# Relation weights mixed inside the edge-placing stage, one evacuation per placing batch, and every fiftieth tile of three gather sums fetched row by row

**Trace summary.** One profiled execution on the slowest core, in us unless ns is written; L12 is line 12 of the kernel. 1 busy time (PEld: TensorE's weight loads), 2 busy tenths in 40 slices (PEclk: granted clock), 3 DMA queues, 4 the chain that ended last, 5 costly groups with the idle time before them and its releaser, 6 DMA issues. The chain is left out here.

```text
span 11658.2 us, 188785 instructions
## 1 busy us (share of the span) xinstructions
PE 7414.7 (64%) x38181; PEld 5349.9 (46%) x38181; DVE 5987.8 (51%) x20923; ACT 3135.3 (27%) x10551; POOL 6563.5 (56%) x6930
## 2 busy tenths in 40 slices
PE   5444435555675555577787566666466666788888
PEld 3222214333333333333333455555455555687877
DVE  5555544333433333455544455555455555677777
ACT  2111110000020000000000344444234444577777
POOL 3666666666426666566665555554455555366664
PEclk5555557666786666677767555566556666899999
DMA  3222223111251111111111111111111111211111
GB/s 97 71 67 72 71 69 80 47 46 46 72 199 45 46 47 47 47 46 46 46 46 45 41 44 42 43 43 38 43 44 43 44 44 43 71 42 42 42 42 41
DMA packets 326947, 637.93 MB, mean 55 GB/s; under 512 B 148074, under 2 KB 196373, under 8 KB 314392
## 3 DMA queue, kind: packets, MB, share of 16 engines
q0 software_dynamic: 220800, 413.59, 13.8%
q1 hardware_dynamic: 96916, 215.41, 5.5%
q10 hardware_dynamic: 8484, 1.48, 0.1%
HBM read 479.04 MB, written 150.92 MB: 54 GB/s over the span
## 5 line engine op out<-in xcount | busy, mean ns | idle before, releaser
L1195 POOL DMA_INDIRECT relsum_rows<-relation_table,tab_idx x1950 | 1844.7, 946 | 1276.8 <-issue 465.7
L1254 PE MATMUL relsum_sums<-relsum_hot,relsum_rows 128*128 128x128 f32 x3900 | 1129.4, 385 | 1197.2 <-issue 612.0
L1254 PEld LDWEIGHTS relsum_sums<-relsum_hot,relsum_rows 128*128 128x128 f32 x3900 | 1006.8, 278 | 1663.1 <-issue 1491.6
L1059 POOL DMA_INDIRECT gat1sum_rows<-gat_table,src_idx x977 | 928.4, 950 | 807.3 <-PE gat1sum_sums L2024 511.0
L1059 POOL DMA_INDIRECT gat2sum_rows<-gat_table,src_idx x977 | 928.2, 950 | 790.4 <-PE gat2sum_sums L2024 518.3
L1059 POOL DMA_INDIRECT conv_rows<-tensor_table,src_idx x997 | 942.9, 946 | 722.6 <-PE conv_sums L2414 315.5
L717 POOL DMA_INDIRECT records<-sort_recs,place_rows x968 | 929.8, 961 | 604.8 <-DVE place_rows L235 321.4
L1195 POOL DMA_INDIRECT gcnsum_rows<-x_table,src_idx x985 | 935.4, 950 | 556.3 <-issue 234.8
L1257 PE MATMUL relsum_streamed<-relsum_wide 128*128 128x512 bf16 x1994 | 1057.4, 530 | 0.0
L1207 DVE TENSOR_SCALAR relsum_hot<-relsum_digits,dst_rel,w 128x128 f32<-128x128 f32 x1994 | 804.7, 404 | 420.0 <-issue 418.9
L2022 PE MATMUL gat2sum_sums<-gat2sum_hot,gat2sum_scaled 128*128 128x128 f32 x1994 | 656.3, 427 | 425.9 <-DVE gat2sum_scaled L1951 318.6
(11 more groups left out here) (422 smaller groups left out, 17083.6 us busy)
## 6 DMA issues: line engine op xcount, KB each, us to landing
relation_table<-table_row SPq DMA_DIRECT2D x30, 2048.0 KB, 6.3
relsum_rows_SP<-relation_table SPq DMA_DIRECT2D x2816, 0.5 KB
relsum_rows_ACT<-relation_table ACTq DMA_DIRECT2D x2816, 0.5 KB
relation_table<-sort_space SPq DMA_DIRECT2D x40, 1024.0 KB
gat1sum_side_rows<-gat_table SPq DMA_DIRECT2D x2560, 0.6 KB
gat2sum_side_rows<-gat_table SPq DMA_DIRECT2D x2560, 0.6 KB
relsum_rows<-relation_table,tab_idx POOLq DMA_INDIRECT x1950
place_lo_wide<-lo_rows SPq DMA_DIRECT2D x121, 256.0 KB
```

The costliest lines, as they stand in the source:

```text
L1059: pool.indirect_dma_start(bufs[:, t % depth, :], None, table, bass.IndirectOffsetOnAxis(ap=idx[:, t:t + 1], axis=0)).then_inc(landed[t % l ...
L1195: pool.indirect_dma_start(rows[:, t % depth, :], None, table, bass.IndirectOffsetOnAxis(ap=idx[:, t:t + 1], axis=0)).then_inc(landed[t % d ...
L1254: pe.matmul(bank[:, 0:P], tile_rows, hot[:, t % HOTS, :], start=True, stop=True).then_inc(s["multiplied"], 1)
```

**Starting point.**

- time, median of 3 runs: 11646.59 us (11632.93 to 11649.91)
- the profiled execution's own time: 11659.95 us
- its span: 11658.2 us
- placing stage, first to last record scatter of GpSimd: 162.7 to 1696.0 us
- first gather sum (relation table), first gather: 1703.9 us
- second message table's stores begin: 3171.4 us
- busy: TensorE, weight loads, VectorE, ScalarE, GpSimd: 64%, 46%, 51%, 27%, 56%
- GpSimd's gathers for the relation sums: 1950, 1844.7 us busy
- rows fetched singly for the relation sums, by SyncE and by ScalarE: 2816 and 2816

**Task.**

```python
# relational layer, twice:
W = jnp.einsum('rb,bdf->rdf', coeff, basis)      # 32 relations from 8 bases
Hr = jnp.einsum('nd,rdf->nrf', h, W)             # the table: node x relation rows of 128
msg = Hr[src, etype] * norm
agg = jax.ops.segment_sum(msg, dst, num_segments=N)
...
# second layer:
weighted = h[src] * edge_weight[:, None]
aggregated = jax.ops.segment_sum(weighted, tgt, num_segments=num_nodes)
```

**Change tried.** The weight mixing leaves the counting stage for the first eight batches of the placing stage, where its matmuls, copies and stores take the place of the table's; the weights are then read back, and the table's 240 matmuls are spread over batches 13 to 120. Within a batch the seven turns of TensorE and ScalarE become one: eight matmuls of 240 down to 30 columns add up all running counts in PSUM, ScalarE copies all of them (128 x 240) at once, and the other matmuls follow. In the three sums `STEP` becomes 50 in place of 80: the two relation sums have 16 + 14 and 18 + 18 tiles fetched by row in place of 10 + 10 and 12 + 12, the third sum 18 + 8 in place of 12.

```diff
@@ -66,6 +66,7 @@
 assert 4 < LAST_TILES <= 8 and USED_GRPS - WHOLE == PHASES
 BANKS = 6
 HOTS = 6
+HALVES = 2
 BIG = 1e30
 EPS = 1e-5
...
-                if 2 <= b < chunks + 2:
-                    mix(b - 2)
...
-            for c in range(chunks):
-                group, k = c // 2, c % 2
-                act.wait_ge(s["mixed"], c + 1)
-                if group >= 2 and k == 0:
-                    act.wait_ge(mix_stored[group % 2], 16 * halves * (group // 2))
-                act.copy(mixed[:, group % 2, k * cols:(k + 1) * cols], mix_ps[c % 4][:, :]).then_inc(s["mix_copied"], 1)
-                if c == 1:
-                    act.wait_ge(s["loaded"], 4 * 3 * 16)
-                    act.copy(recs[:, :, R_SRC], ints["src"][:, :])
-                    act.copy(recs[:, :, R_W], floats["w"][:, :])
-                    act.copy(recs[:, :, R_W1], floats["w1"][:, :])
-                if c in stage_after:
-                    i = stage_after.index(c)
-                    width = pieces[i].stop - pieces[i].start
-                    act.wait_ge(s["attrs_loaded"], 6 * 16 * (i + 1))
-                    act.copy(recs[:, pieces[i], R_EA:R_EA + 4], ea_in[:, 0:width, :])
-                    act.copy(recs[:, pieces[i], R_LEN:R_LEN + LEN], len_in[:, 0:width, :]).then_inc(s["attrs_staged"], 1)
+            act.wait_ge(s["loaded"], 4 * 3 * 16)
+            act.copy(recs[:, :, R_SRC], ints["src"][:, :])
+            act.copy(recs[:, :, R_W], floats["w"][:, :])
+            act.copy(recs[:, :, R_W1], floats["w1"][:, :])
+            for i, piece in enumerate(pieces):
+                width = piece.stop - piece.start
+                act.wait_ge(s["attrs_loaded"], 6 * 16 * (i + 1))
+                act.copy(recs[:, piece, R_EA:R_EA + 4], ea_in[:, 0:width, :])
+                act.copy(recs[:, piece, R_LEN:R_LEN + LEN], len_in[:, 0:width, :]).then_inc(s["attrs_staged"], 1)
...
-    chunks, per_batch = REL * D // cols, 2
-    made_at = 1
+    chunks = REL * D // cols
+    mixes = D * D // HALVES // cols
+    groups = mixes // 2
+    made_at = groups + 5
...
-        def table_chunks(b):
-            return range(max(0, (b - made_at) * per_batch), min(BLKS * chunks, (b - made_at + 1) * per_batch))
+        def made_before(b):
+            return max(0, b - made_at) * BLKS * chunks // (SBATCHES - made_at)
+
+        def outputs(b):
+
+
+            if b < groups:
+                return range(2 * b, 2 * b + 2)
+            return range(mixes + made_before(b), mixes + made_before(b + 1))
...
+            def store_mixed(group):
+                sp.wait_ge(s["table_out"], 2 * group + 2)
+                for half in range(HALVES):
+                    at = half * (D * D // HALVES) + group * 2 * cols
+                    sp.dma_start(weights_dram[:, at:at + 2 * cols],
+                                 mixed[half * P // HALVES:(half + 1) * P // HALVES, group % 2, :]).then_inc(mix_stored[group % 2], 16)
+
+            def load_weights():
+                for h in range(2):
+                    sp.wait_ge(mix_stored[h], 16 * HALVES * groups // 2)
+                sp.dma_start(weights.rearrange("d (r f) -> d r f", r=REL),
+                             weights_dram[0:REL, :].rearrange("r (d f) -> d r f", d=D)).then_inc(s["weights_in"], 16)
+
             def store(half):
-                sp.wait_ge(s["table_out"], 4 * half + 4)
+                sp.wait_ge(s["table_out"], mixes + 4 * half + 4)
...
-            def make_table(n):
-                blk, c = n // chunks, n % chunks
+            def make(n):
+                if n >= 2:
+                    pe.wait_ge(s["table_out"], n - 1)
+                if n < mixes:
+                    pe.matmul(out_ps[n % 2][:, :], coeff_t[:, :], basis[:, n * cols:(n + 1) * cols], start=True,
+                              stop=True).then_inc(s["table_made"], 1)
+                    return
+                blk, c = (n - mixes) // chunks, (n - mixes) % chunks
+                if n == mixes:
+                    pe.wait_ge(s["weights_in"], 16)
                 if c == 0:
                     pe.wait_ge(s["x_ready"], blk + 1)
-                if n >= 2:
-                    pe.wait_ge(s["table_out"], n - 1)
                 pe.matmul(out_ps[n % 2][:, :], x_t[:, blk % 2, :], weights[:, c * cols:(c + 1) * cols], start=True,
                           stop=True).then_inc(s["table_made"], 1)
...
-                left = list(table_chunks(b))
+                left = list(outputs(b))
                 pe.wait_ge(s["hot"], b + 1)
+                for k in range(SB):
+                    mm = pe.matmul(taken[j][:, k:SB, 0:BLKS], hot_lo[:, j, k, :], over_rows(hot_hi[:, j, k, :], SB - k),
+                                   start=k == 0, stop=True, skip_group_check=True)
+                mm.then_inc(s["added"], 1)
                 for k in range(SB):
                     pe.matmul(own[j][:, k, 0:BLKS], earlier[:, j, k, :], hot_hi[:, j, k, :], start=k == 0, stop=True,
                               skip_group_check=True)
-                    if k:
-                        pe.wait_ge(s["taken_copied"], b * (SB - 1) + k)
-                        pe.matmul(own[j][:, k, 0:BLKS], hot_lo_t[:, j, k, :], taken_in[:, k % 2, :], start=False, stop=True,
-                                  skip_group_check=True)
-                    pe.matmul(taken[j][:, 0:BLKS], hot_lo[:, j, k, :], hot_hi[:, j, k, :], start=k == 0, stop=True,
-                              skip_group_check=True).then_inc(s["added"], 1)
-                    if left and k in (2, 5):
-                        make_table(left.pop(0))
+                if left:
+                    make(left.pop(0))
+                pe.wait_ge(s["taken_copied"], b + 1)
+                for k in range(1, SB):
+                    pe.matmul(own[j][:, k, 0:BLKS], hot_lo_t[:, j, k, :], taken_in[:, j, k - 1, :], start=False, stop=True,
+                              skip_group_check=True)
                 pe.wait_ge(s["based"], b + 1)
                 for k in range(SB):
                     for digit in (high, low):
                         mm = pe.matmul(own[j][:, k, 0:BLKS], hot_lo_t[:, j, k, :], digit[:, j, :], start=False, stop=True,
                                        skip_group_check=True)
                 mm.then_inc(s["owned"], 1)
+                for n in left:
+                    make(n)
...
-            def keep_table(n):
+            def keep(n):
+                act.wait_ge(s["table_made"], n + 1)
+                if n < mixes:
+                    group, at = n // 2, n % 2 * cols
+                    if group >= 2 and n % 2 == 0:
+                        act.wait_ge(mix_stored[group % 2], 16 * HALVES * (group // 2))
+                    act.copy(mixed[:, group % 2, at:at + cols], out_ps[n % 2][:, :]).then_inc(s["table_out"], 1)
+                    return
+                n -= mixes
                 half, at = n // 4, n % 4 * cols
-                act.wait_ge(s["table_made"], n + 1)
+                if half == 2 and n % 4 == 0:
+                    for h in range(2):
+                        act.wait_ge(mix_stored[h], 16 * HALVES * groups // 2)
                 if half >= 3 and n % 4 == 0:
                     act.wait_ge(stored[half % 3], 16 * (half // 3))
                 act.copy(made[half % 3][:, at:at + cols], out_ps[n % 2][:, :]).then_inc(s["table_out"], 1)
@@ -698,12 +712,10 @@
 
             keep_x(0)
             for b in range(SBATCHES):
-                left = list(table_chunks(b))
-                for k in range(1, SB):
-                    act.wait_ge(s["added"], b * SB + k)
-                    act.copy(taken_in[:, k % 2, :], taken[b % 2][:, 0:BLKS]).then_inc(s["taken_copied"], 1)
-                    if left and k in (3, 6):
-                        keep_table(left.pop(0))
+                act.wait_ge(s["added"], b + 1)
+                act.copy(taken_in[:, b % 2, :, :], taken[b % 2][:, :, 0:BLKS]).then_inc(s["taken_copied"], 1)
+                for n in outputs(b):
+                    keep(n)
...
@@ -1085,7 +1097,7 @@
 
 
 
-    STEP = 80
+    STEP = 50
     ROW = 4 * D
     AT_ONCE = 32
 
@@ -1519,7 +1531,7 @@
         acc1 = ctx.enter_context(env.nc.sbuf_tensor("rel_acc", [P, 1, ACC], F32))
         prepare = ReloadAndPrepare(env, inp, records, weights_dram[REL:2 * REL, :], weights, acc)
         sum_over_slots(env, "relsum1", env.tab_idx, table, env.w1, acc1, beside=prepare, banks=4, stream=512,
-                       aside=(("SP", 222, 10), ("ACT", 262, 10)))
+                       aside=(("SP", 204, 16), ("ACT", 229, 14)))
         second_table(env, weights, table, acc1[:, 0, :], inp["L0_gnn_bias1"])
 
     class FromX(Beside):
@@ -1527,7 +1539,7 @@
             pass
 
     sum_over_slots(env, "relsum2", env.tab_idx, table, env.w1, acc[:, 0:1, :], beside=FromX(), stream=512,
-                   aside=(("SP", 63, 12), ("ACT", 103, 12)))
+                   aside=(("SP", 73, 18), ("ACT", 98, 18)))
 
     finish_layer(env, "relout", RelationalEnd(env, acc), x_table)
 
```

(56 more changed lines are left out.)

**After the run.** Slower: a run takes 5.0% more time than it did.

The changed kernel takes 12229.93 us (median of 8 runs, 12205.64 to 12244.51) against 11648.05 us for the kernel before (8 runs); the ratio is 1.0497, 95% interval 1.0485 to 1.0508. It was forecast slower, at 12,450 us in a range of 11,500 to 13,000.

What follows compares the result with a forecast made beforehand. The prediction took SyncE's row-by-row fetching to set the sums' pace, outweighing the gains in placing and counting: 11,647 - 200 (placing) - 25 (counting) + 1,030 (sums) = 12,450 us, range 11,500 to 13,000.

Steps and rivals of the forecast that it cites:

- Direction and mechanism of the sums: In the sums, SyncE's 112 us a tile can't keep up with fifty tiles in 72 us, so its pace rules; slower, 0.75.
- The forecast's rival: In the sums, SyncE's pace is set by the sum, not its issue: about 11,300 us; chance of a faster kernel 0.22.
- Size of the sums: All three sums together: +1,030 us, taken between a case of 112 us a tile and one of 88 us.
- the lower bounds of 230 and 270: Relation sums, if less traffic lets SyncE near 88 us a tile: they end about 230 and 270 us later.
- the upper case: Relation sums at 112 us a SyncE tile: they end about 580 and 680 us later.
- TensorE already waits 15 times, 140.2 us: Sums of the old kernel: TensorE's waits for SyncE's rows, taken as a sign that SyncE only just keeps up.
- Placing: Placing stage: one copy a batch in place of seven brings it towards the scatters' pace; 200 us booked, 330 at best.
- Counting: Counting stage: without the mixing, VectorE loses waits of 1.72 us in about 16 batches, 25 us gained.

**Why the prediction was right in direction and 220 us too high.**

**The main cause, stated outright.** The change is slower because SyncE issues its 128 single-row transfers of a side tile at 0.71 to 0.72 us each in the two relation sums, 91 to 93 us a tile, while the sum could go through fifty tiles in 72 us (1427 us for 997 tiles before). The kernel takes the tiles in order, so TensorE stopped at 32 of SyncE's 34 side tiles, for 818.9 us of matmul waits in all, and the relation sums grew by 533.9 us, the third sum by 99.7 us. With the row part put into the old kernel alone the time was 12278.6 us, 1.0542 of before; with the placing part alone it was 11593.04 us, 0.9949. With the same side tiles but only 64 rows fetched for each it was 11493.23 us, and no matmul waited for a row.

**Direction and mechanism of the sums: right.** The step compared SyncE's time for one tile of 128 rows with the time of the fifty tiles between two of its own. That is what decided it. A rival reading, that two buffers give too little lead, was tried: with four buffers for SyncE the kernel still took 12191.01 us. The DMA engines were no limit either: their mean busy share in the first sum fell from 0.21 to 0.18, and in 18 us of the running sum the packets of SyncE's queue took 0.2% of all 16 engines' time, by our estimate 3% of one engine (16 x 0.2%) if all of them ran on one. The Trainium skill, page "DMA: Bandwidth & Descriptors", section "Rules for kernel authors", says that issuing from more engines shares the same 16 DMA engines and saves issue time only. The trace agrees as far as it goes: the DMA engines were 18% busy, and the issue time, 92.7 us a tile in the first sum, was what counted.

The forecast's rival, that SyncE's pace is set by the sum that it feeds, was half true. The pace does depend on it: a row every 0.96 us while the sum ran, 0.42 us while GpSimd and TensorE stood. But beside the running sum a tile would take 128 x 0.96 = 123 us against 72, so the sums had to wait, and nothing was gained.

**Size of the sums: this term missed.** The forecast took 1,030 us, between 112 us a tile (0.88 us a row, as seen at every eightieth tile) and 88 us. Measured: 245.2 + 288.7 us for the relation sums, near the lower bounds of 230 and 270, and 99.7 us for the third, where 200 had been booked; 634 us in all. Three things were mis-sized.

First, SyncE's pace isn't a constant. In one stall, with GpSimd idle for 19.04 us, it issued 43 rows in 18 us; beside the running sum it issued 19. So every stall shortens itself, and the mean tile settled at 92.7 and 91.0 us; weighing the upper case as heavily as the lower was wrong.

Second, the third sum's tile was charged with 88 us (405.50 / 588 us a row), seen in the old kernel's first tiles of that sum, where SyncE waited for nothing. At every fiftieth tile it was 1461.75 / 18 = 81.2 us; TensorE's matmuls there waited 16 times, 162.3 us, and in the stalls of this sum, with GpSimd standing too, SyncE issued a row every 0.49 us, beside the running sum every 0.65 us.

Third, the reckoning itself. The forecast's 580, 680 and 200 us don't follow from its own figures: 16 x 40, 18 x 40 and 18 x 16 us are 640, 720 and 288. And tiles times (tile's time - 72 us) is too much even with the measured pace: 16 x 20.7 + 18 x 19.0 = 673 us, where 533.9 were lost. In the first sum SyncE's first tile, number 204, is due about 204 x 1.43 = 292 us after the first gather; SyncE began it 167.7 us after that gather (1636.3, 1804.0). So it had 124 us for it and not 72, and 52 us of the 139 are explained. The rest isn't attributed.

**"TensorE already waits 15 times, 140.2 us": misread.** That row adds up matmuls and weight loads. The matmuls alone waited 83.9 us, 10 times, in the relation sums of the old kernel, all in the second; in the first none waited for a row. SyncE was near its limit there, but less late than was said.

**Placing: the step that failed.** The forecast booked 200 us of at most 330, since one exchange between TensorE and ScalarE replaces seven. The stage gained 41.9 us, from 12.8 to 12.4 us a batch, where the scatters alone need 10.0. The step that failed is "a wait that goes is time gained". The wait was real, and it went: TensorE's weight loads had waited 320.9 us of 800 us for ScalarE's copies, now 35.2. But other idle time took its place: they now waited 138.8 us, 47 times, for VectorE's `place_earlier`, for which there had been no such wait, and in every second batch eight small matmuls, which start within 0.2 us in the others, were spread over 2.9 to 7.7 us, with gaps of some 1.2 us put down to issue. TensorE's working time isn't the limit either: with one-pass table matmuls, 255 us less of it in 1400 us, the stage lasted 1485.7 in place of 1491.4 us. What sets the 12.4 us hasn't been settled.

**Counting: right.** 25 us booked, 25.5 us gained; the matmuls that VectorE had waited for are gone, and its pairs come every 3.0 us in place of 4.8.

**Sum of the steps.** 11,648 - 25.5 - 41.9 + 634 = 12,215 us by the measured terms, beside 12,229.93 us. The forecast charged 396 us too much for the sums and credited 158 us too much to placing; the two misses partly covered each other, so that it came within 220 us is in part luck.

**What to carry to other kernels.**

Before giving a helper engine more of a stream that is consumed in order, set its time for one piece against the time of the pieces between two of its own. Once the first is longer the helper becomes the limit; in this kernel two buffers more didn't change that (12191.01 us). Fetching only half of each helping piece took the stall away (11493.23 us), but that kernel left the other rows out; pieces half as large with nothing left out, or one piece split between two helpers, were not tried. And when a pair of engines waits for each other, look at what else either of them waits for in the same stretch, and for gaps with no releaser, before booking the whole wait as a gain.

**What the runs showed of the hardware that was not expected.**

- The pace of single-row transfers of 512 bytes from SyncE: 0.95 us a row in an 18 us stretch beside GpSimd's gathers, 0.42 us with GpSimd and TensorE idle. ScalarE's went from 18 / 11 = 1.6 us to 18 / 48 = 0.38 us in the same two stretches. Over both relation sums SyncE's row took 0.96 us with the sum running, 0.87 us with TensorE standing and GpSimd still gathering, 0.42 us with both standing: the pace goes with GpSimd's gathers and not with TensorE's work.
- Where the rows lie makes no difference: cut to 1,024 rows of the table, SyncE needed 0.73 and 0.70 us a row, as against 0.72 and 0.71. Why the third sum's rows come every 0.63 us, in part beside running gathers, isn't explained.
- Taking 255 us of TensorE's work out of 1400 us of the placing stage changed the stage by 5.7 us, and the granted clock there was 0.50 (the 1.2 GHz level throughout) in place of 0.62. The kernel before, with seven exchanges a batch, also had 0.50 there.
